# A graph-attention kernel: at every second unit GpSimd waits for the unit before to land, and announces it, ahead of its own gathers

## The diff under test

A unit with an even number greater than 0 announces its predecessor ahead of its own first gather, so GpSimd stands until the predecessor's four gathers have landed. A unit with an odd number announces its predecessor behind its own four gathers, as before. `ANNOUNCE` is still G = 4, so the condition in the loop holds only for the even units, at g = 0.

```diff
 ANNOUNCE = G
+DRAIN = 2
@@
                 for g in range(G):
-                    if u and g == ANNOUNCE:
+                    if u and g == (0 if u % DRAIN == 0 else ANNOUNCE):
                         announce(u - 1)
                     nc.gpsimd.indirect_dma_start(
                         out=work[:, (r * G + g) * TW:(r * G + g + 1) * TW], out_offset=None, in_=h_tab,
                         in_offset=bass.IndirectOffsetOnAxis(ap=srcT[:, u * G + g:u * G + g + 1], axis=0)).then_inc(gathered[r], 16)
-                if u and ANNOUNCE == G:
+                if u and u % DRAIN and ANNOUNCE == G:
                     announce(u - 1)
```

## The program it belongs to

```python
xn = _layernorm(x)                              # 6250 nodes x 256
h = (xn @ W).reshape(n, 8, 32)
a1 = jnp.sum(h * attn_l, axis=-1); a2 = jnp.sum(h * attn_r, axis=-1)
e = leaky_relu(a1[src] + a2[dst], 0.2)          # 206250 edges x 8 heads
ex = jnp.exp(e - seg_max[dst])
alpha = ex / segment_sum(ex, dst)[dst]
message = h[src] * alpha[:, :, None]            # a gather of rows of h
x = x + segment_sum(message, dst) + bias + mix(xn)
x = x + ffn(_layernorm(x))
```

## Where the time went without the edit

| | before |
|---|---|
| time, median of 3 (us) | 2511.77 (2510.95 to 2513.19) |
| the profiled execution's time / its span (us) | 2514.92 / 2513.2 |
| busy: PE / DVE / ACT / POOL (us) | 1964.2 / 1650.9 / 956.9 / 1580.8 |
| first and last gather (L687) start at (us) | 76.9 and 2108.1 |
| queue of the gathers, share of 16 DMA engines | 33.3% |
| share of the 16 DMA engines from 500 to 1000 us | 0.55 |
| granted TensorE clock, mean | 0.87 |

### One profiled run, no edit

The page is one execution under the profiler, slowest core; times in us unless marked ns, Lnnn a source line. Parts: engine busy times, 40 slices in busy tenths (PEclk is TensorE's granted clock), DMA queues, the critical chain, the costliest instruction groups (busy, mean ns, idle before and its releaser), DMA issues.

```text
span 2513.2 us, 32716 instructions
## 1 busy us (share of the span) xinstructions
PE 1964.2 (78%) x8711; PEld 1429.5 (57%) x8711; DVE 1650.9 (66%) x3559; ACT 956.9 (38%) x2085; POOL 1580.8 (63%) x1713
## 2 busy tenths in 40 slices
PE   8577678677777777777777768888786668899998
PEld 6455555455554555555555556666665444577776
DVE  7576766666766766666676667777677887433335
ACT  5433333333333333333343333223233556333332
POOL 5677777777777777777777777777777774000000
PEclk9888878887888888878887788888888779999999
DMA  7455555555555555555555556555565452100000
GB/s 250 132 147 150 147 144 153 145 147 146 149 143 150 146 147 149 144 146 149 146 147 148 142 152 174 167 168 165 167 165 147 137 137 78 41 19 13 19 19 27
DMA packets 164182, 330.66 MB, mean 132 GB/s; under 512 B 35700, under 2 KB 82394, under 8 KB 164014
## 3 DMA queue, kind: packets, MB, share of 16 engines
q0 software_dynamic: 78144, 220.11, 33.3%
q1 hardware_dynamic: 84418, 108.26, 14.3%
q10 hardware_dynamic: 1452, 0.38, 0.1%
HBM read 302.21 MB, written 26.39 MB: 131 GB/s over the span
## 4 chain that ended last, share of the span: by engine, by line
POOL 36%; issue 21%; PE 19%; DVE 9%; DMA 6%; POOLq 5%; ACT 2%; DVEq 1%; SPq 0%; ACTq 0%
POOL work L687 36%; PE bank L1221 7%; DMA work<-h_tab,cols 5%; PE bank L1211 5%; POOLq L680 4%; PE bank L1159 3%; DVE work L1629 3%; PE bank L964 2%; DVE zs L1569 1%; DVE acc L1637 1%; DVEq L1550 1%; DVE a2c L1571 1%; DVE a2c L1574 1%; DVE a2c L1573 1%; ACT work L784 1%
## 5 line engine op out<-in xcount | busy, mean ns | idle before, releaser
L687 POOL DMA_INDIRECT work<-h_tab,cols x1612 | 1529.0, 949 | 505.7 <-issue 470.6
L1159 PE MATMUL bank<-work 128*128 128x264 f32 x3608 | 1084.4, 456 | 10.9 <-DVE work L1629 10.9
L1159 PEld LDWEIGHTS bank<-work 128*128 128x128 f32 x3608 | 791.6, 227 | 192.8 <-issue 31.3
L1629 DVE TENSOR_TENSOR work<-work,bank 128x1024 f32<-128x1024 f32 x451 | 545.8, 1210 | 8.8 <-DVE X L1602 5.8
L790 ACT ACTIVATE bank<-a2c 128x64 f32<-128x64 f32 x226 | 51.5, 228 | 1198.9 <-DVE a2c L1576 1198.7
L1035 PE MATMUL bank<-a2p,work 128*128 x1808 | 95.3, 195 | 426.6 <-ACT work L784 415.7
L1569 DVE TENSOR_REDUCE zs<-bank 128x128 f32<-128x384 f32 x226 | 125.0, 553 | 454.6 <-POOLq L676 454.5
L1035 PEld LDWEIGHTS bank<-a2p,work 128*128 128x128 bf16 x1808 | 77.5, 104 | 514.1 <-issue 507.6
L1463 DVE TENSOR_TENSOR work<-bank,cols 128x1024 f32<-128x1024 f32 x226 | 274.5, 1215 | 0.0
L784 ACT ACTIVATE work<-work,ones 128x1024 bf16<-128x1024 bf16 x226 | 259.5, 1148 | 7.4
L782 ACT ACTIVATE work<-work,pcol 128x1024 bf16<-128x1024 bf16 x226 | 256.0, 1133 | 10.4 <-DMA work<-dst_d 10.4
(11 more groups left out here) (300 smaller groups left out, 1941.7 us busy)
## 6 DMA issues: line engine op xcount, KB each, us to landing
work<-dst_d SPq DMA_DIRECT2D x226, 256.0 KB, 3.9
work<-h_tab,cols POOLq DMA_INDIRECT x1612
h_tab<-acc SPq DMA_DIRECT2D x49, 132.0 KB, 2.4
xnt_d<-qx_c SPq DMA_DIRECT2D x49, 128.0 KB, 2.5
q2t_d<-qx_c SPq DMA_DIRECT2D x49, 128.0 KB, 2.8
out<-wqkv SPq DMA_DIRECT2D x15, 384.0 KB, 2.5
X<-x SPq DMA_DIRECT2D x5, 1024.0 KB, 11.9
qx_c<-xnt_d SPq DMA_DIRECT2D x17, 128.0 KB
```

Source lines behind the costliest of these rows:

```text
L687: nc.gpsimd.indirect_dma_start(out=work[:, (r * G + g) * TW:(r * G + g + 1) * TW], out_offset=None, in_=h_tab, in_offset=bass.IndirectOffs ...
L1159: ins = mm(bank[MB[n % len(MB)]][:, 0:TW], hot[b % HQ][:, s * G + g, :], M[n % MS][:, g, :], start=(g == 0), stop=(g == G - 1))
L1629: v.tensor_tensor(m, a, ex, ALU.mult).then_inc(msg_ready, 1)
```

## On the chip

Run time went up by 19.5%.

The changed kernel takes 3002.08 us (median of 8, 2997.18 to 3006.03) against 2512.13 us before (median of 8, 2510.62 to 2514.41): ratio 1.1951, 95% interval 1.1938 to 1.1964, so 490 us slower.

A forecast was written before the change was run, and what follows sets the result against it. GpSimd's gathers were taken to set the pace in the graph stage. 2512 us before, plus 201 drains of 2.4 us (482 us), less 3 us at the end, gave 2991 us, range 2890 to 3130, with chance 0.96 of slower.

The forecast's parts named there:

- The limit and the count: Graph stage: GpSimd's 1612 gathers, one every 1.26 us, fill 2031 us; 201 exposed waits add 482 us, nothing taken back.
- The strongest rival: Gathers after each drain: shortened by as much as the wait, time about 2505 us; chances 0.02 faster, 0.02 the same.
- The size of one drain: GpSimd's stop at units 2, 4, ... 402: 2.3 us landing plus 0.4 restart in place of 0.3 gap, 2.4 us each.
- 2.3 us from the end of a gather to its landing: At each drain: assumed mean wait, taken between readings of about 1.7 us and 3.8 us.
- 0.4 us for the restart: At each drain, from the landing to the next gather: 0.4 us in place of the usual gap of 0.3 us.
- a landing 3.8 us after the end under load: Gather beside a load of the row of destinations: ended at 1438.02, landed at 1441.84, read as the longer case.
- the end of the last gather's traffic: Kernel's last gather: ended at 2109.02, traffic gone by 2110.75, about 1.7 us later, with nothing beside it.
- The dear end of its outlook: All drains: if most meet loads of destinations, 3.8 us each, the kernel takes about 3280 us.
- The part of the loads: Drains beside loads of destinations: landing takes longer, 3.8 us; most meeting one about 3280 us, nearly none about 2870 us.
- The end: After the last gather: the unit before the last is known some 5 us earlier, VectorE may gain about 3 us.

## Afterwards

### Why the prediction was right, and which of its terms were off

**The cause.** The kernel is 490 us slower because GpSimd, which paces the 2031 us of the graph stage with a gather every 1.26 us, stands still at 201 places, the drains, until a transfer has landed. The mean gap there is 2.77 us in place of 0.32, and 201 x 2.45 = 492 us. A kernel that has only the wait ahead of the gathers, and the announcement behind them as before, is already 382 us slower than before. With the wait behind two further gathers, and the other large load beside them (the row of destinations that each batch reads, 256 KB) made small, the cost is nil (2515.5 us against 2518.1).

**The limit and the count.** The prediction said that GpSimd is the limit, that it has no idle stretch to pay from, that 201 waits become exposed, and that each adds straight to the time. All of this held: the gathers' own busy time stayed (1529.0 to 1527.9 us), and their idle time took the whole loss. The strongest rival, gathers that become shorter after a drain, is out: 948 ns against 949.

**The size of one drain.** It said 2.4 us and 2.45 were measured, but two of its terms were off and by luck cancelled. It took 2.3 us from the end of a gather to its landing; the usual value is 1.85 us, and with the late ones about 2.0 (mean gap 2.77 less the restart). In the kernel before, the same 201 units landed 2.46 us after that end in the mean: 118 of them met a load of destinations (2.85 us; the others 1.90), and now only 32 do (2.58; the others 1.88). It took 0.4 us for the restart; it is 0.78 us, since the announcement stands between the wait and the gather. With the announcement moved behind the gather the restart is 0.26 us and the kernel takes 2911.6 us, or 2898.7 us with it behind all four, so about 90 to 100 us of the 490 are that one instruction's place, which the prediction didn't see.

**Two misread rows.** The prediction took a transfer that the chain of waits shows from 1438.32 to 1441.84 us for the gather that had ended at 1438.02, and so had a landing 3.8 us after the end under load. In the chain a transfer's piece begins where its own gather begins: the gather started at 1438.32 and ended at 1439.27, so the landing came 2.6 us after its end. And it took the end of the last gather's traffic, 1.7 us after its end at 2109.02, for the landing. The landing is told by the last announcement, at 2111.3, the end of this line (the view of the announcement's line in the kernel before, 2100 to 2120 us; first and last start):

```profile
L676 POOLq EVENT_SEMAPHORE  x3: 17/17/17, 2100.8 to 2111.3; - x3
```

So this gather took 2.3 us from its end to its landing. The one reading was 1.2 us too long and the other 0.6 too short, and the 2.3 us taken between them was near the mean of the kernel before (2.46). The dear end of its outlook, 3280 us with every drain meeting a load, was too dear: 201 gaps of 3.36 us, the mean of the drains that met one, would give an estimate of 3120 us.

**The part of the loads.** That a load of destinations makes a landing late was right: 3.36 us of gap with one, 2.66 without, and with the loads made small the late landings nearly vanish. How many drains meet one was left between none and most; in the changed kernel it is 32 of 201, with a drain in every fourth unit 54 of 100, and with the wait behind two gathers 105 of 201. The stretch that I count as a meeting is 5.3 us long, and a batch of the changed kernel, with its one load, 11.2 us, so by an estimate chance alone would make it about one in two. In the changed kernel 161 of the 201 awaited gathers start 3 to 5 us from the nearest load, so the loads run in step with the drains. Its batches wait for the announcements that the drains release (960 us of waiting on VectorE), which could hold them there; no run varied that, and the reason is open.

**The end.** About 3 us were expected back after the last gather, because the last unit but one would be announced earlier, and 3.2 us came, but not for that reason: before and after the change a unit is announced in the median 0.02 us after its landing. It is the last drain that costs next to nothing, as the work on the unit before runs on through it. The stretch after the last gather is 401.9 us in the changed kernel and 402.8 with the wait alone; it is 405.1 in the kernel before and 404.5 with a drain in every fourth unit, where the last unit has no drain.

**TensorE's clock.** The granted clock over the gathers' stretch fell from 0.84 to 0.78 of full speed, a mixture of its two levels (1.2 and 2.4 GHz), and its sums take 492 in place of 456 ns; before that TensorE had stood idle for longer between batches. It cost nothing that shows, since the chain of waits that ended last has only 14% of the span on TensorE, and GpSimd's gaps add up to the loss.

The Trainium skill (DMA: Bandwidth & Descriptors, "Anatomy of one DMA") puts a transfer that GpSimd issues at a fixed 2.0 us and its bytes at 436 GB/s beyond. For the 132 KB of a gather that is an estimate of 2.3 us. This case's trace has 2.8 us from the gather's start and 1.85 us from its end, so the estimate lies between; what GpSimd loses is the second of them and the restart.

### What to carry to other kernels

Where the engine that issues transfers sets the pace, a wait for one of its own transfers is free only if the work already issued behind that transfer covers its landing and the restart: here the third gather behind the awaited one is due 3.75 us after its start, so two gathers between them cover the usual landing (2.8 us from the gather's start) and the restart (0.78), and not the landings that meet another load; four gathers, as in the kernel before, cover nearly all of those too (mean gap 0.32 us). Put any signal that the wait allows behind the next issue, not ahead of it: the gather then restarts 0.26 us after the landing, and the signal still goes out 0.03 us after it. And read in the timeline which instruction a transfer's piece in the chain belongs to before taking a duration from it.

### What the runs showed of the hardware

- GpSimd's queue runs ahead of its gathers. In the kernel before, an announcement that stands behind four gathers in the program comes in the median 0.02 us after the landing it waits for, and 1.9 us before the fourth of those gathers starts. A gather whose issue can be made ready follows the one before it after 0.30 us, and follows the landing it waits for after 0.26 us. With a wait and one semaphore increment as an announcement ahead of it, it starts 0.74 us after that announcement, 0.78 us after the landing.
- Within the 1.8 us from the end of a gather to its landing the traffic itself takes less than half. In the changed kernel a gather ended at 1503.56 and landed at 1505.38. The DMA share from 1503 us, in slices of 0.1 us, shows its traffic from about 1504.2 to 1504.9, with 0.6 us ahead of it and 0.3 to 0.5 us behind it (a packet counts in the slice in which it starts, and the last one of data takes 0.16 us from 1504.87):

```profile
DMA  9923572000009992754000000000000000000045
```

- The Trainium skill (the same page and section) lays most of the fixed cost on the receipt of the write. Here 0.3 to 0.5 us pass between the last traffic and the landing, so for this gather from DRAM to SBUF the trace gives it a smaller part.
- A load of destinations (256 KB) beside a gather puts its landing off by 0.7 to 0.8 us in the mean: the mean gap is 3.36 us with one and 2.66 without in the changed kernel, 3.48 and 2.65 with a drain in every fourth unit. Without a load the awaited gather lands 1.9 us after its end in the mean, in these two kernels and in the kernel before.
